# First pass of a two-layer kernel: VectorE tests for a slice's counted statistics behind the next eviction, and aggregates one statistics operation later

## What was changed

Two things are moved, both in DVE's pass1. The wait for z_counted stands behind the eviction and not ahead of it. And the counting of a slice is cut in two: its first bn_stats stands ahead of the aggregation, the other seven behind it. z_stat takes the range of operations for this; its own waits (cell and evicted) go with the first one, its signal z_counted with the last. The instructions are the same in number and size.

```
-            def z_stat(i, c, j):
+            def z_stat(i, c, j, pairs=range(PAIRS)):
                 s = c % SLOTS
-                if j == 0 and from_round(i, c, SLOTS):
-                    dve.wait_ge(cell, CELLS * (SLOTS * i + c - 3))
-                dve.wait_ge(evicted, 4 * (SLOTS * i + c) + j + 1)
-                for r in range(PAIRS):
+                if pairs[0] == 0:
+                    if j == 0 and from_round(i, c, SLOTS):
+                        dve.wait_ge(cell, CELLS * (SLOTS * i + c - 3))
+                    dve.wait_ge(evicted, 4 * (SLOTS * i + c) + j + 1)
+                for r in pairs:
                     last = dve.bn_stats(z_tup[:, s, j, 2 * r:2 * r + 2, :].rearrange("p h t -> p (h t)"),
...
-                last.then_inc(z_counted, 1)
+                if pairs[-1] == PAIRS - 1:
+                    last.then_inc(z_counted, 1)
...
                     counted = j > 1 or from_round(i, c, 1)
+                    evict(i, c, j)
                     if counted:
                         dve.wait_ge(z_counted, 4 * b + j - 1)
-                    evict(i, c, j)
+                    if j > 0 or from_round(i, c, 1):
+                        z_stat(*slice_before(i, c, j, 1), range(1))
                     if counted:
                         z_aggregate(*slice_before(i, c, j, 2))
                     if j > 0 or from_round(i, c, 1):
-                        z_stat(*slice_before(i, c, j, 1))
+                        z_stat(*slice_before(i, c, j, 1), range(1, PAIRS))
```

## What the kernel has to compute

```
def reference(x, L0_conv_weight, L0_conv_bias, L1_conv_conv_w, ...):
    # layer 0: _L0_conv_ref multiplies by wT, made from the Clifford table and the weight
    x = x + _L0_conv_ref(_gn(x), L0_conv_weight, L0_conv_bias)
    # layer 1: batchnorm, sign, grouped conv with sign(w)*scale, batchnorm, + residual, PReLU
    x = x + _L1_conv_ref(_gn(x), L1_conv_conv_w, ...)
    return x
```

## Baseline

| | |
|---|---|
| median of three runs | 4488.86 us (4488.47 to 4490.48) |
| span of the profiled execution (its own time is not given apart from it) | 4487.7 us |
| granted TensorE clock, mean | 0.992 |
| busy over the span: PE, DVE, ACT, POOL | 95%, 93%, 85%, 33% |
| first pass, slices of the page | about 1,690 us, DMA share 0.95, 316 to 320 GB/s |
| two later passes, slices of the page | DMA 394 to 408 GB/s |
| L759, DVE, evictions | 512 of 1284 ns, 657.3 us; idle before them 118.0 us, of it 76.7 behind L768 |
| L768, DVE, statistics | 4096, 822.7 us |

### One profiled run, no edit

One profiled execution on the slowest core, in us unless ns is written; L12 is line 12 of the kernel. 1 busy time (PEld: TensorE's weight loads), 2 busy tenths in 40 slices (PEclk: granted clock), 3 DMA queues, 4 the chain that ended last, 5 costly groups with the idle time before them and its releaser, 6 DMA issues.

```text
span 4487.7 us, 81369 instructions
## 1 busy us (share of the span) xinstructions
PE 4269.4 (95%) x21700; PEld 2707.2 (60%) x21956; DVE 4158.1 (93%) x9974; ACT 3795.5 (85%) x5265; POOL 1469.1 (33%) x3476
## 2 busy tenths in 40 slices
PE   6999999999999997999999996999999999999999
PEld 5999999999999996444444443444444444444443
DVE  5999999999999998999999998999999999999998
ACT  7999999999999996777777775888787878788786
POOL 3888888888888886000000000000000000000000
PEclk9999999999999998999999998999999999999999
DMA  5999999999999998999999998999999999999998
GB/s 186 320 318 320 316 319 317 320 317 320 316 319 317 320 316 303 407 408 408 408 408 408 408 408 319 391 396 395 395 395 395 395 395 394 394 395 394 396 394 322
DMA packets 946134, 1612.16 MB, mean 359 GB/s; under 512 B 27762, under 2 KB 421746, under 8 KB 946098
## 3 DMA queue, kind: packets, MB, share of 16 engines
q1 hardware_dynamic: 946098, 1611.74, 99.2%
HBM read 940.55 MB, written 671.09 MB: 359 GB/s over the span
## 4 chain that ended last, share of the span: by engine, by line
DMA 30%; PE 27%; DVE 17%; SPq 12%; issue 8%; ACT 6%; DVEq 0%; POOL 0%; ACTq 0%
DMA out<-ring_x 16%; DMA h_scratch<-ring_x 15%; PE psV L1045 14%; PE psT L1028 8%; SPq L417 7%; DVE ring_x L976 5%; DVE early L768 4%; DVE ring_x L994 3%; ACT ring_x L628 3%; PE psV L1042 3%; SPq L401 2%; DVE ring_z L759 2%; ACT ring_g L573 2%; SPq L363 2%; DVE ring_x L989 1%
## 5 line engine op out<-in xcount | busy, mean ns | idle before, releaser
L1045 PE MATMUL psV<-W0T,ring_gT 128*128 128x128 f32 x8192 | 1080.4, 275 | 47.9 <-issue 33.2
L1045 PEld LDWEIGHTS psV<-W0T,ring_gT 128*128 128x128 f32 x8192 | 1077.1, 192 | 33.7
L768 DVE BATCH_NORM_STATS2 early<-ring_z 128x6 f32<-128x128 f32 x4096 | 822.7, 274 | 0.0
L759 DVE SCALAR_TENSOR_TENSOR ring_z<-psV,x_r,ring_x 128x1024 f32<-128x1024 f32 x512 | 657.3, 1284 | 118.0 <-DVE early L768 76.7
L663 ACT ACTIVATE late<-ring_x,minus_b 128x512 f32<-128x512 f32 x1024 | 639.5, 707 | 0.0
L852 DVE BATCH_NORM_STATS2 h_tup<-ring_x 128x6 f32<-128x512 uint16 x1024 | 630.9, 678 | 0.5
L472 POOL TENSOR_SCALAR ring_y<-ring_z,u_r,u_nm 128x1024 f32<-128x1024 f32 x508 | 601.0, 1199 | 35.6 <-POOL gn L491 35.6
L579 ACT ACTIVATE ring_g<-ring_x,x_ms 128x1024 f32<-128x1024 f32 x512 | 585.2, 1143 | 0.0
L566 ACT ACTIVATE ring_gT<-psT 128x1024 f32<-128x1024 f32 x512 | 523.7, 1023 | 49.9 <-PE psT L1028 24.1
L1028 PE MATMUL psT<-ident,ring_x 128*128 128x128 f32 x4096 | 539.4, 275 | 4.0 <-ACT rank_lhs L585 0.4
L628 ACT ACTIVATE ring_x<-ring_x,bn_c 128x2048 f16<-128x2048 f32 x256 | 533.4, 2084 | 5.3 <-DVE bn_c L834 5.3
(11 more groups left out here) (161 smaller groups left out, 5559.9 us busy)
## 6 DMA issues: line engine op xcount, KB each, us to landing
ring_x<-in_x SPq DMA_DIRECT2D x128, 2048.0 KB, 8.7
y_scratch<-ring_y SPq DMA_DIRECT2D x128, 2048.0 KB, 13.2
ring_x<-y_scratch SPq DMA_DIRECT2D x512, 512.0 KB, 9.2
out<-ring_x SPq DMA_DIRECT2D x256, 1024.0 KB, 11.6
h_scratch<-ring_x SPq DMA_DIRECT2D x256, 512.0 KB, 10.8
ring_y<-y_scratch SPq DMA_DIRECT2D x64, 2048.0 KB, 10.9
ring_z<-y_scratch SPq DMA_DIRECT2D x64, 2048.0 KB, 11.0
ring_g<-h_scratch SPq DMA_DIRECT2D x64, 1024.0 KB, 13.0
```

The costliest lines, as they stand in the source:

```text
L759: dve.scalar_tensor_tensor(out=ring_z[:, c % 2, cols], in0=psV[:, j % 2, :], scalar=x_r[:, s, j:j + 1], in1=ring_x[:, s, cols], op0=ALU.mu ...
L768: last = dve.bn_stats(z_tup[:, s, j, 2 * r:2 * r + 2, :].rearrange("p h t -> p (h t)"), ring_z[:, c % 2, SL * j + 2 * S * r:SL * j + 2 * S ...
L1045: last = pe.matmul(psV[:, j % 2, P * r:P * (r + 1)], ring_gT[:, j, P * r:P * (r + 1)], W0T[:, :], start=False, stop=(r % 4 == 3))
```

## Forecast, written ahead of the run

DVE was taken to bound the first pass, its evictions stalled by register work behind the late z_counted wait. Loop 51.1, tail 0.3 and end 2.2 us sum to 53.6: 4488.86 becomes 4435 us, range 4425 to 4461.

## Measured

The kernel now needs 1.1% less time.

| | before | changed |
|---|---|---|
| median | 4489.12 us (4 runs, 4488.47 to 4490.48) | 4439.52 us (4 runs, 4434.59 to 4441.80) |
| span of the profiled execution | 4487.7 us | 4432.8 us |
| ratio | | 0.9888, 95% interval 0.9875 to 0.9901 |

The change makes the kernel 1.1% faster. The prediction was 4435 us, between 4425 and 4461: 53.6 us less, where the median fell by 49.6. The profiled execution took 4434.59 us, the other three 4439 to 4442; where these 5 us lie was not found, since the runs without a profile have no trace. Two executions among the experiments, one of nine in experiment 3 (7393.25 us) and one of ten in experiment 9 (11665.29 us), were in a slow state, and the ratios leave them out.

The account below looks back on a forecast made before the run.

Parts of the forecast that it names:

- DVE's late self-wait leads the loop: First pass: DVE's eviction idles 0.21 us behind its own statistics; DVE leads, PE follows through psV buffers, ACT follows PE.
- The loop, 51.1 us: First pass loop: 119 units fall from 13.17 to 12.74 us each, 51.1 us saved.
- Tail 0.3 and end 2.2: First pass: 0.3 us saved in the tail's first unit, 2.2 at the end, where the last unit's product is evicted late.
- What the gap is made of: Before DVE's loop eviction: of 0.22 us idle, about 0.18 is register work behind the late wait, 0.03 the wait itself.
- DVE's freed slice: DVE's slice in the loop falls from 3.30 to 3.12 us, bounds 3.0 and 3.30; a unit needs at most 12.5.
- What makes 12.74: Loop unit after the change: four ACT slices (12.4 us), plus the rank copy and a turn that must wait for it.
- POOL and the later aggregation: Aggregation starts 0.19 us later relative to its eviction, yet POOL gets it earlier; POOL needs 12.45 us, fitting into 12.74.
- DMA: Loads and stores of the first pass: 12.5 us a unit, under 12.74; as rival bound 4461 us, wholly unclosed 4488, 7%.
- The rival from the Trainium skill: DVE's gap before the eviction stays, since the pipe empties between operations anyway: 4489 us, nothing gained; 9% with its partial case.
- the first rival: DVE's gap before the eviction stays: 4489 us, or about 4470 if it falls to 0.15 us; 9%.

Follow-up runs that it names:

- experiment 3: Kernel before with two more long-met waits (mixed, evicted) ahead of each eviction: 4500.64 us, ratio 1.0024.
- experiment 9: Kernel before with ACT's rank copy moved ahead of the last step's mean: 4489.27 us, ratio 0.9998.
- Experiment 1: Changed kernel with the z_counted wait put back ahead of the eviction, the split of the counting kept: 4488.07 us, ratio 0.9998.
- experiment 2: Kernel before with z_counted put last of the three waits ahead of the eviction, aggregation untouched: 4436.43 us, ratio 0.9883.
- experiment 10: Kernel before with z_counted last of the three waits ahead of the eviction, and ACT's rank copy ahead of the last mean: 4430.66 us, ratio 0.9871.
- experiment 8: Changed kernel with ACT's rank copy moved ahead of the last step's mean: 4403.11 us, ratio 0.9808.
- Experiment 7: Changed kernel with ACT squaring only half of each slice (output not the reference's, run for time alone): 4432.58 us, ratio 0.9871.
- experiment 4: Changed kernel with two more long-met waits (mixed, evicted) ahead of each eviction: 4438.91 us, ratio 0.9890.

## Afterwards

### Why the prediction was right, step by step

- **DVE's late self-wait leads the loop.** Right. Experiment 1 brings the stall and the time back together, and the rank copy's saving is worth nothing in the kernel before and 36 us (30 by the profiled spans) in the changed one.
- **The loop, 51.1 us.** Measured 50.9. It rested on ACT's and PE's pace in the first loop units, before DVE's lag had used up the two buffers (12.74), and the changed kernel runs the whole loop at 12.741.
- **Tail 0.3 and end 2.2.** Measured 0.34 and 2.21 (the 2.2 was chosen between 1.9 and 2.5, so that it is met to 0.01 is luck). Not in the sum: 0.70 us of start-up and 0.75 in the later passes. The terms fit the profiled execution; the medians fell by 4 us less than the sum, and no trace shows where.
- **What the gap is made of.** Right, and more nearly than experiment 2 by itself suggests. The prediction took 0.18 of the 0.22 us for the register work of two instructions behind the late test, and 0.03 for the test. Experiment 3 shows 0.09 for one more such instruction, and 0.03 stands wherever the eviction itself carries the late test (constant units before, slice 0 of experiment 10). What the expectation of experiment 2 missed is that in three slices of four the test became an instruction of its own, which costs 0.08 to 0.10 like a register instruction.
- **DVE's freed slice.** I took 3.12 between 3.0 and 3.30; it is 2.99, the lower bound, with the eviction overlapping the last statistics. At 12.74 us a unit this made no difference, as the prediction said; at the 12.48 of experiment 8 a slice of 3.12 would have stood just at the limit (4 x 3.12 = 12.48).
- **What makes 12.74.** The number was right, its parts only half: I read it as ACT's four slices (12.4), the rank copy and a turn that must wait for it. The waiting turn was the right part; the sum of ACT's slices was near the number but did not set it. Experiment 7 shows that ACT's work is not it (12.71 with a lighter ACT) and experiment 8 that the wait of PE for the rank copy is (12.48 without it).
- **POOL and the later aggregation.** Right: POOL waits for ACT instead, and even seven operations later cost nothing.
- **DMA.** Right that it does not bind: the share is 0.98 and the unit follows ACT and PE. Taking share times unit as a fixed demand (12.5 engine-us) was too careful, for in experiment 8 the share is again 0.98 at 12.48 us.
- **The rival from the Trainium skill** ("VectorE: DVE Perf Modes", "The DRAIN you can't avoid": the semaphore between chained DVE operations costs nothing extra). This case's runs do not agree where a wait is met late and further sequencer instructions stand behind it: 0.21 us before the eviction in the loop, none in the changed kernel, and 49.6 us of the median. Where the eviction itself carries the late wait they come near it, with 0.03 us. They agree for a wait that is met early: experiment 4 adds two and pays nothing.
- **A slip in the first rival.** Its partial case, a gap of 0.15 us, saves 25 us in the loop by its own sum; that gives 4464 us and not "about 4470". Nothing else hangs on it.

### What to carry to other kernels

Read the pace of "everything but the bottleneck" from a stretch in which the bottleneck has not yet filled its buffers: here four units at the start of the loop gave the time after the change to 0.01 us a unit. Keep every sequencer instruction, register work and other tests alike, out of the stretch between a wait that is met late and the operation it holds, or better, put that wait behind the next long instruction: what stands behind a late wait is paid, what stands ahead of it is free. The order of the waits in the text does not decide this. The compiler chooses which one the operation itself carries, so read the compiled order: with the late wait last in the text, three slices of four in the loop and all in the constant units had it on an instruction of its own. And when two engines are near the same pace, judge a second saving only after the first is in: the same edit was worth 0 us in one kernel and 30 to 36 in the other.

### What the runs showed of the hardware that was not expected

- Each instruction of DVE's sequencer from a late test to the eviction cost 0.08 to 0.10 us, be it register work or only the test: gaps of 0.03, 0.11 to 0.13, 0.21 and 0.30 us with none, one, two and three of them. Waits that were already met, ahead of the late one or where none is late, cost nothing that can be seen.
- Where nothing that it waits for is late, an eviction of 1024 columns starts before the record of the last statistics operation ends: 2.99 us a slice (1681.86 to 1684.85), 0.1 less than with a gap of zero.
- Where an engine never idles, its records grow longer than its work: in experiment 8 ACT's rank copy is shown with 1.04 us for 0.27, at starts that are 12.48 us apart. Pace is to be read there from starts, not from durations or busy time.
